# First layer of the experts in the straight code as plain float32 products, without rounded parts and remainders

## The chip, the cores and the metric

The kernel runs on one core of one Trainium2 chip. The metric is the time of one execution on the device in microseconds (us). The kernel before takes 1057.36 us in the median of three runs (1057.1 to 1057.6).

## The reference

One transformer layer on x of 8 sequences x 512 tokens x 128 channels, all float32: attention with 16 heads of 64, then a mixture of 16 experts, two for each token. The change lies in the experts alone, so only they stand here in full:

```python
x = x + attn(layernorm(x), wqkv, wo, q_norm_w, k_norm_w)     # unchanged
x2d = layernorm(x).reshape(4096, 128)
logits = x2d @ router_w.T + router_b                          # 16 experts
vals, idx = top_k(logits, 2); gates = softmax(vals)
capacity = ceil(1.25 * 4096 * 2 / 16)                         # 640 rows for each expert
slot = expert * capacity + position                           # rows beyond the capacity are dropped
packed = zeros(16 * 640 + 1, 128).at[slot].set(x_rep)[:-1].reshape(16, 640, 128)
h = gelu(einsum('ecd,edf->ecf', packed, w1) + b1)             # 128 -> 512: the first layer
expert_out = einsum('ecf,efd->ecd', h, w2) + b2               # 512 -> 128: the second layer
out = (expert_out[slot] * gate).sum over the two experts of a token
x = x + out
```

## The kernel before

The program has two parts. The attention part (up to about 860 us of the span) also computes the router and sends the normalized rows of all sequences but the last to their slots in `packed`, a buffer in device memory. The function `experts` is the second part, straight code with no loop on the chip. Its five instruction streams are written out by hand and meet by semaphores.

Before the first product GpSimd sends the last sequence's rows, eight indirect scatters (line 118). TensorE meanwhile runs six products (line 1311) that nobody reads. SyncE then loads the rows of experts 0 and 1 from `packed` into `xe` (640 rows of 128 channels and one number, the row's goal).

For each expert of 640 rows:

- `slots_in`: TensorE transposes the five tiles of `xe` into `bank_x` (line 1275).
- `slots_out`: VectorE copies the goals (line 1171), then makes `xeT_hi`, the transposed rows rounded to the format float32r (lines 1172 and 1173), and `xeT_lo`, the remainder (lines 1175 and 1176).
- `split_w1`: VectorE makes `w1_hi` and `w1_lo` in the same way from the expert's first-layer weights `w1` (lines 1183 and 1185). The listings and the trace call them `w_hi` and `w_lo`, since they leave numbers out of names.
- `hidden`: TensorE computes the first layer in four chunks of 128 hidden channels. A chunk is two halves of 320 rows in `bank_h`, each the sum of three products (line 1290): w_hi x xeT_hi, w_hi x xeT_lo and w_lo x xeT_hi.
- ScalarE adds the bias and takes gelu of the chunk's 640 columns into `hT` (line 1257). `bank_h` holds two chunks, so a chunk waits for the activation of the one two before it.
- `outputs`: TensorE computes the second layer from `hT` and `w2` in plain float32: five tiles of 128 rows, each four products that sum into `bank_y` (line 1304; line 1321 for the last expert).
- `add_bias`: VectorE adds b2 into `ye` (line 1223), in two parts of two and three tiles; GpSimd scatters these to `results` (line 1153).

TensorE's order in one turn of the loop over e is: hidden(e) chunks 0 and 1, outputs(e-1) tiles 0 and 1, hidden(e) chunks 2 and 3, slots_in(e+1), outputs(e-1) tiles 2 to 4. In this text a turn is one such pass, and a pair is two chunks of `hidden`.

`w1`, `w2` and `xe` each have two buffers. SyncE's queue issues for each e: the first-layer weights of expert e+2 when `s_w1s` says that VectorE has split those of expert e; the second-layer weights of e+1 when both parts of `ye` of e-1 are done (`s_ye`); and the rows of e+2 when `s_xT` says that the transposed rows of expert e are copied. After the last expert SyncE loads the results by token, VectorE and ScalarE weight and add them, and SyncE stores the output.

Of the kernel before, what the change touches and what calls it, by code (L numbers as in the profile page):

```python
# [1025 lines left out]
def experts(nc, x, xn2, scatter_at, routed, w1, w2, b1, b2, ident, s_mark, s_at, s_rows, s_scat, s_routed, s_w1, s_w2, s_b,  # L1026
# [7 lines left out]
    with ExitStack() as ctx:  # L1034
# [19 lines left out]
        w1_hi = sb("w1_hi", [P, 2, F], F32R)  # L1054
        w1_lo = sb("w1_lo", [P, 2, F], F32R)
        xeT_hi = sb("xeT_hi", [P, 2, CAP], F32R)
        xeT_lo = sb("xeT_lo", [P, 2, CAP], F32R)
# [15 lines left out]
        s_xhi = sem("s_xhi")  # L1073
        s_w1hi = sem("s_w1hi")
        s_w1s = sem("s_w1s")
# [21 lines left out]
        with nc.Block() as block:  # L1097

            @block.sync
            def _(sp):  # L1100
# [12 lines left out]
                for e in range(E - 1):  # L1113
                    if e + 2 < E:
                        sp.wait_ge(s_w1s, e + 1)
                        load_w1(e + 2, e % 2)
                    if e > 0:
                        sp.wait_ge(s_ye, ye_count(e - 1, 1))
                        load_w2(e + 1, (e + 1) % 2)
                    if e + 2 < E:  # L1120
                        sp.wait_ge(s_xT, e + 1)
                        load_slots(e + 2, e % 2)
# [35 lines left out]
            def _(dve):  # L1158
# [9 lines left out]
                def slots_out(e, par):  # L1168

                    dve.wait_ge(s_xTp, e + 1)  # L1170
                    v.tensor_copy(goals[:, e, :], xe[:, par, :, C:ROW].rearrange("p j a -> p (j a)")).then_inc(s_goals, 1)
                    v.tensor_copy(xeT_hi[:, par, 0:512], bank_x[:, 0, :])
                    v.tensor_copy(xeT_hi[:, par, 512:CAP], bank_x[:, 1, 0:CAP - 512]).then_inc(s_xhi, 1)
                    dve.wait_ge(s_xhi, e + 1)
                    v.tensor_tensor(out=xeT_lo[:, par, 0:512], in0=bank_x[:, 0, :], in1=xeT_hi[:, par, 0:512], op=ALU.subtract)
                    v.tensor_tensor(out=xeT_lo[:, par, 512:CAP], in0=bank_x[:, 1, 0:CAP - 512],
                                    in1=xeT_hi[:, par, 512:CAP], op=ALU.subtract).then_inc(s_xT, 1)

                def split_w1(e, par):
                    if e > 1:  # L1180
                        dve.wait_ge(s_hp, e * 4 - 4)
                    dve.wait_ge(s_w1[par], e * 8 + (16 - 8 * par))
                    v.tensor_copy(w1_hi[:, par, :], w1[:, par, :]).then_inc(s_w1hi, 1)
                    dve.wait_ge(s_w1hi, e + 1)
                    v.tensor_tensor(out=w1_lo[:, par, :], in0=w1[:, par, :], in1=w1_hi[:, par, :],
                                    op=ALU.subtract).then_inc(s_w1s, 1)
# [3 lines left out]
                split_w1(0, 0)  # L1190
                slots_out(0, 0)
                split_w1(1, 1)
# [34 lines left out]
                for e in range(2, E):  # L1227
                    split_w1(e, e % 2)
                    add_bias(e - 2, e % 2, 0)
                    slots_out(e, e % 2)  # L1230
                    add_bias(e - 2, e % 2, 1)
# [36 lines left out]
            def _(pe):  # L1268
# [9 lines left out]
                def hidden(e, par, chunks):  # L1278

                    if 0 in chunks:  # L1280
                        pe.wait_ge(s_xT, e + 1)
                        pe.wait_ge(s_w1s, e + 1)
                    for c in chunks:
# [3 lines left out]
                        for hf in range(2):  # L1287
                            cols = slice(hf * HALF, (hf + 1) * HALF)
                            for a, b in ((w1_hi, xeT_hi), (w1_hi, xeT_lo), (w1_lo, xeT_hi)):
                                last = t.matmul(bank_h[:, c % 2, hf, 0:HALF], a[:, par, chunk], b[:, par, cols],  # L1290
                                                start=(b is xeT_hi and a is w1_hi), stop=(a is w1_lo))
# [98 lines left out]
```

## Time and profile before

| | us |
|---|---|
| median of three runs | 1057.36 |
| lowest, highest | 1057.1, 1057.6 |
| profiled execution, whole | 1055.64 |
| its span, first to last instruction | 1053.9 |
| TensorE busy | 971.2 |
| VectorE busy | 767.0 |
| GpSimd busy | 713.2 |
| ScalarE busy | 684.1 |
| first hidden product of the experts begins | 884.10 |
| last second-layer product begins | 1024.6 |

The profile shows one execution. Times inside it count from the first instruction. Products that follow each other overlap in the trace: the distance between the starts of two records is what a product costs in the stream, and its duration is longer, since it holds the way through the array. A window is a stretch of the span, and the granted clock is the share of TensorE's 2.4 GHz that the chip grants there (0.50 is 1.2 GHz).

### The profile page before, as it was taken

The numbers are of one execution on the slowest core, as the hardware profiler recorded it, in microseconds if no ns is written. First come the engines' busy times: TensorE is split into PE (matmuls) and PEld (weight loads), VectorE is DVE, ScalarE is ACT, GpSimd is POOL, SyncE is SP. The second block draws the span as 40 slices with busy tenths as digits, with TensorE's granted clock in tenths as the row PEclk, the third lists the DMA queues.
The fourth block names the chain that finished last, engine by engine and source line by source line (L and its number), as shares of the span: only waits on it lengthen the run. The fifth ranks groups of instructions, "written<-read, shape, count | busy, mean of one in ns | idle before, by whom it ended". The sixth has DMA issues, their size and how long they took to land. (4 is left out here: it accounts for less than half of the span.)

```text
span 1053.9 us, 19296 instructions
## 1 busy us (share of the span) xinstructions
PE 971.2 (92%) x6486; PEld 684.4 (65%) x6486; DVE 767.0 (73%) x2238; ACT 684.1 (65%) x1731; POOL 713.2 (68%) x614
## 2 busy tenths in 40 slices
PE   2869999999999999999999999999999867999980
PEld 2546676667666766676667666666766545999980
DVE  4658878877888788878888888798789643444435
ACT  4548867886878687858886878688678612333323
POOL 4757776787777777877887788778877612555561
PEclk9789999999999999999999999999999987999995
DMA  4950000010000000000100000000100102444417
GB/s 152 322 161 22 22 32 11 25 36 29 27 24 27 29 26 24 33 23 26 36 27 27 26 26 27 29 24 28 36 19 25 43 12 69 119 122 134 132 55 249
DMA packets 62242, 60.98 MB, mean 58 GB/s; under 512 B 11143, under 2 KB 46254, under 8 KB 61888
## 3 DMA queue, kind: packets, MB, share of 16 engines
q1 hardware_dynamic: 57536, 52.12, 15.7%
q0 software_dynamic: 4608, 7.62, 2.2%
q8 instruction: 52, 0.85, 0.3%
q14 instruction: 46, 0.38, 0.1%
HBM read 40.26 MB, written 21.31 MB: 58 GB/s over the span
## 5 line engine op out<-in xcount | busy, mean ns | idle before, releaser
L620 DVE CUSTOM_DVE_ANT_0 bank_s<-bank_s,hidden 128x128 f32<-128x128 f32 (+3 forms) x512 | 239.7, 510 | 94.0 <-PE bank_s L880 93.5
L741 ACT ACTIVATE prob<-bank_s,negm 128x128 f32<-128x128 f32 (+3 forms) x512 | 263.3, 523 | 10.0 <-DVE negm L620 10.0
L451 POOL TENSOR_TENSOR swp<-sc,sinw 128x512 f32<-128x512 f32 x128 | 162.3, 1289 | 107.2 <-DVE sc L693 107.2
L880 PE MATMUL bank_s<-qkT 64*128 64x128 f32 (+3 forms) x1024 | 209.0, 485 | 0.0
L430 POOL TENSOR_TENSOR rot<-rot,swp 128x512 f32<-128x512 f32 x128 | 171.7, 1362 | 45.4 <-DVE rot L655 44.1
L921 PE MATMUL bank_t<-ident,prob 128*128 128x128 f32 x1280 | 189.9, 279 | 4.9 <-DVE probT L599 4.0
L444 POOL TENSOR_TENSOR rstd<-ssv,half 128x16 f32<-128x16 f32 x64 | 186.8, 2919 | 5.0
L764 ACT ACTIVATE raw<-bank_m 128x384 f32<-128x384 f32 x248 | 121.5, 490 | 98.7 <-PE bank_m L902 98.6
L921 PEld LDWEIGHTS bank_t<-ident,prob 128*128 128x128 f32 x1280 | 143.2, 141 | 35.7 <-DVE probT L599 20.5
L942 PE MATMUL bank_o<-probT,raw 128*64 128x512 f32 (+3 forms) x1024 | 154.1, 444 | 7.6 <-DVE outT L609 7.0
L942 PEld LDWEIGHTS bank_o<-probT,raw 128*64 128x64 f32 x1024 | 68.8, 138 | 106.8 <-issue 89.2
L1153 POOL DMA_INDIRECT results<-ye,goal x80 | 79.8, 998 | 75.0 <-DVE ye L1223 59.8
L771 ACT ACTIVATE qkT<-bank_m 128x512 f32<-128x512 f32 x128 | 76.9, 601 | 67.4 <-PE bank_m L966 67.1
L880 PEld LDWEIGHTS bank_s<-qkT 64*128 64x128 f32 x1024 | 77.9, 186 | 53.3 <-issue 32.4
L900 PE MATMUL bank_m<-w_hi,xnT_hi 128*128 128x384 f32 x248 | 109.1, 440 | 1.2 <-ACT raw L764 1.2
L599 DVE COPY probT<-bank_t 128x512 f32<-128x512 f32 (+1 forms) x128 | 105.1, 821 | 3.4 <-PE bank_t L921 3.4
L741 ACT ACTIVATION_READ_ACCUMULATOR prob<-bank_s,negm 128x1 f32 x512 | 104.6, 204 | 0.0
L1257 ACT ACTIVATE hT<-bank_h,b 128x640 f32<-128x640 f32 x64 | 50.9, 795 | 81.2 <-PE bank_h L1290 78.6
L966 PEld LDWEIGHTS bank_m<-ident,rot 128*128 128x128 f32 x512 | 58.2, 144 | 61.3 <-issue 43.4
L966 PE MATMUL bank_m<-ident,rot 128*128 128x128 f32 x512 | 81.4, 283 | 11.9 <-POOL rot L430 10.3
L118 POOL DMA_INDIRECT packed<-xn,scatter_at x64 | 71.3, 1115 | 23.9 <-issue 23.5
L655 DVE TENSOR_TENSOR rot<-sc,cosw 128x512 f32<-128x512 f32 x128 | 86.8, 718 | 0.0
(138 smaller groups left out, 1595.9 us busy)
## 6 DMA issues: line engine op xcount, KB each, us to landing
invT<-inverse SPq DMA_DIRECT2D x128, 128.0 KB, 2.8
w<-in_w SPq DMA_DIRECT2D x32, 256.0 KB, 2.9
packed<-empty SPq DMA_DIRECT2D x10, 516.0 KB, 5.8
xe<-packed SPq DMA_DIRECT2D x16, 322.5 KB, 3.6
results<-empty SPq DMA_DIRECT2D x8, 512.0 KB, 6.7
inverse<-rinvT SPq DMA_DIRECT2D x256, 1.0 KB
rows<-results SPq DMA_DIRECT2D x16, 256.0 KB, 5.3
x<-in_x SPq DMA_DIRECT2D x8, 256.0 KB, 2.8
```

The costliest lines, as they stand in the source:

```text
L430: g.tensor_tensor(out=rot[:, half_tiles, :], in0=rot[:, half_tiles, :], in1=swp[:, half_tiles, :], op=ALU.add).then_inc(s_rope, 1)
L444: g.tensor_tensor(out=rstd[:, :], in0=ssv[:, :], in1=half[:, 0:1].to_broadcast([P, 16]), op=ALU.pow).then_inc(s_rstd, 1)
L451: last = g.tensor_tensor(out=dst[:, :, :, lo:lo + D // 2], in0=src[:, :, :, hi:hi + D // 2], in1=tab[:, :, None, lo:lo + D // 2].to_broadc ...
L599: v.tensor_copy(probT[:, :, 0:r + 1, r * P:(r + 1) * P], bank_t[:, :, 0:(r + 1) * P].rearrange("p h (j k) -> p h j k", k=P)).then_inc(s_pr ...
L620: v.tensor_tensor_reduce(out=bank_s[:, q % 2, h, 0:(q + 1) * P], in0=bank_s[:, q % 2, h, 0:(q + 1) * P], in1=hidden[:, T - (q + 1) * P:T], ...
L741: return a.activation(prob_tile(h, q), bank_s[:, q % 2, h, 0:(q + 1) * P], ACT.Exp, scale=-1.0, bias=negm[:, q, h:h + 1], accum_out=psums[ ...
L764: a.activation(raw[:, step.slot(2), i, :], projection_bank(n, i, bank_s, bank_m), ACT.Copy).then_inc(s_raw, 1)
L880: last = t.matmul(bank_s[:, q % 2, h, 0:keys], qkT[D * h:D * h + D, par, 0, q * P:keys], qkT[D * h:D * h + D, par, 1, 0:keys], start=True, ...
L900: t.matmul(bank, xnT_hi[:, tokens], w_hi[:, p, :], start=True, stop=False)
L921: last = t.transpose(bank_t[:, h, j * P:(j + 1) * P], prob[:, h, PROB_OFF[r] + j * P:PROB_OFF[r] + (j + 1) * P], ident[:, :])
L942: last = t.matmul(bank_o[D * h:D * h + D, j * P:T], raw[:, step.slot(-1), j, 2 * P + D * h:2 * P + D * h + D], probT[:, h, j, j * P:T], st ...
L966: last = t.transpose(bank_m[:, (2 * a + i) * P:(2 * a + i + 1) * P], rot[:, 2 * w + i, a * P:(a + 1) * P], ident[:, :])
```

## The change

The first layer of each expert is computed by one plain float32 product for each chunk and half, instead of three of the rounded format. `w1_hi`, `w1_lo`, `xeT_hi` and `xeT_lo` go, with the operations that made them. `xeT` holds the transposed rows as they are, and the weights are read from `w1` where the load put them. Two waits change with that. TensorE waits for the load of `w1` itself ahead of each expert's chunk 0. And SyncE may overwrite a buffer of `w1` only after the last product of `hidden` that reads it, so its wait for the split (`s_w1s`) becomes a wait for the four chunks of expert e (`s_hp`).

```diff
-        w1_hi = sb("w1_hi", [P, 2, F], F32R)
-        w1_lo = sb("w1_lo", [P, 2, F], F32R)
-        xeT_hi = sb("xeT_hi", [P, 2, CAP], F32R)
-        xeT_lo = sb("xeT_lo", [P, 2, CAP], F32R)
+        xeT = sb("xeT", [P, 2, CAP])
...
                     if e + 2 < E:
-                        sp.wait_ge(s_w1s, e + 1)
+                        sp.wait_ge(s_hp, e * FC + FC)
                         load_w1(e + 2, e % 2)
...
                     v.tensor_copy(goals[:, e, :], xe[:, par, :, C:ROW].rearrange("p j a -> p (j a)")).then_inc(s_goals, 1)
-                    v.tensor_copy(xeT_hi[:, par, 0:512], bank_x[:, 0, :])
-                    v.tensor_copy(xeT_hi[:, par, 512:CAP], bank_x[:, 1, 0:CAP - 512]).then_inc(s_xhi, 1)
-                    dve.wait_ge(s_xhi, e + 1)
-                    v.tensor_tensor(out=xeT_lo[:, par, 0:512], in0=bank_x[:, 0, :], in1=xeT_hi[:, par, 0:512], op=ALU.subtract)
-                    v.tensor_tensor(out=xeT_lo[:, par, 512:CAP], in0=bank_x[:, 1, 0:CAP - 512],
-                                    in1=xeT_hi[:, par, 512:CAP], op=ALU.subtract).then_inc(s_xT, 1)
-
-                def split_w1(e, par):
-                    if e > 1:
-                        dve.wait_ge(s_hp, e * 4 - 4)
-                    dve.wait_ge(s_w1[par], e * 8 + (16 - 8 * par))
-                    v.tensor_copy(w1_hi[:, par, :], w1[:, par, :]).then_inc(s_w1hi, 1)
-                    dve.wait_ge(s_w1hi, e + 1)
-                    v.tensor_tensor(out=w1_lo[:, par, :], in0=w1[:, par, :], in1=w1_hi[:, par, :],
-                                    op=ALU.subtract).then_inc(s_w1s, 1)
+                    v.tensor_copy(xeT[:, par, 0:512], bank_x[:, 0, :])
+                    v.tensor_copy(xeT[:, par, 512:CAP], bank_x[:, 1, 0:CAP - 512]).then_inc(s_xT, 1)
...
-                split_w1(0, 0)
                 slots_out(0, 0)
-                split_w1(1, 1)
                 slots_out(1, 1)
...
                 for e in range(2, E):
-                    split_w1(e, e % 2)
                     add_bias(e - 2, e % 2, 0)
...
                     if 0 in chunks:
                         pe.wait_ge(s_xT, e + 1)
-                        pe.wait_ge(s_w1s, e + 1)
+                        pe.wait_ge(s_w1[par], e * 8 + (16 - 8 * par))
...
-                            for a, b in ((w1_hi, xeT_hi), (w1_hi, xeT_lo), (w1_lo, xeT_hi)):
-                                last = t.matmul(bank_h[:, c % 2, hf, 0:HALF], a[:, par, chunk], b[:, par, cols],
-                                                start=(b is xeT_hi and a is w1_hi), stop=(a is w1_lo))
+                            last = t.matmul(bank_h[:, c % 2, hf, 0:HALF], w1[:, par, chunk], xeT[:, par, cols],
+                                            start=True, stop=True)
                         last.then_inc(s_hp, 1)
```

On TensorE, the end of one turn and the first chunk of the next stand before as follows (x12 counts products as written; the last entries of a row name the semaphores waited for):

```order
L1275 MATMUL bank_x<-ident,xe 128x128 [waits s_xT,s_xe0]
L1275 MATMUL bank_x<-ident,xe 128x128 x4
L1304 MATMUL bank_y<-w,hT 128x128 x12
L1290 MATMUL bank_h<-xeT_hi,w_hi 128x320 [waits s_h,s_w1s,s_xT]
L1290 MATMUL bank_h<-xeT_lo,w_hi 128x320
L1290 MATMUL bank_h<-xeT_hi,w_lo 128x320
L1290 MATMUL bank_h<-xeT_hi,w_hi 128x320
L1290 MATMUL bank_h<-xeT_lo,w_hi 128x320
L1290 MATMUL bank_h<-xeT_hi,w_lo 128x320
```

The same place of TensorE in the changed kernel:

```order
L1253 MATMUL bank_x<-ident,xe 128x128 [waits s_xT,s_xe0]
L1253 MATMUL bank_x<-ident,xe 128x128 x4
L1281 MATMUL bank_y<-w,hT 128x128 x12
L1267 MATMUL bank_h<-xeT,w 128x320 [waits s_h,s_w1_0,s_xT]
L1267 MATMUL bank_h<-xeT,w 128x320
```

Six products of a chunk have become two, and the wait for the split weights has become one for their load. Nothing else moves in TensorE's order.

On VectorE, the beginning of its stream in `experts` stands before as follows:

```order
L1189 TENSOR_TENSOR gap<-routed 128x32 [waits s_routed]
L1183 CAST w_hi<-w 128x512 [waits s_w1_0]
L1185 TENSOR_TENSOR w_lo<-w,w_hi 128x512 [waits s_w1hi]
L1171 CAST goals<-xe 128x5 [waits s_xTp]
L1172 CAST xeT_hi<-bank_x 128x512
L1173 CAST xeT_hi<-bank_x 128x128
L1175 TENSOR_TENSOR xeT_lo<-bank_x,xeT_hi 128x512 [waits s_xhi]
L1176 TENSOR_TENSOR xeT_lo<-bank_x,xeT_hi 128x128
```

And in the changed kernel:

```order
L1170 TENSOR_TENSOR gap<-routed 128x32 [waits s_routed]
L1165 CAST goals<-xe 128x5 [waits s_xTp]
L1166 COPY xeT<-bank_x 128x512
L1167 COPY xeT<-bank_x 128x128
```

The split of the weights ahead of the goals is gone, and the two subtractions behind the copies.

On SyncE, the loads of the first turns stand in the same order in both kernels. Before:

```order
L1102 DMA xe<-packed 128x5x129 [waits s_scat]
L1102 DMA xe<-packed 128x5x129
L1105 DMA w<-in_w 128x512 [waits s_w1s]
L1102 DMA xe<-packed 128x5x129 [waits s_xT]
L1105 DMA w<-in_w 128x512 [waits s_w1s]
L1108 DMA w<-in_w 128x4x128 [waits s_ye]
```

And in the changed kernel:

```order
L1096 DMA xe<-packed 128x5x129 [waits s_scat]
L1096 DMA xe<-packed 128x5x129
L1099 DMA w<-in_w 128x512 [waits s_hp]
L1096 DMA xe<-packed 128x5x129 [waits s_xT]
L1099 DMA w<-in_w 128x512 [waits s_hp]
L1102 DMA w<-in_w 128x4x128 [waits s_ye]
```

Only what the loads of the first-layer weights wait for has moved: from VectorE's split to TensorE's products.

## Rows read from the trace of the kernel before

**Rows 1.** The page's busy times: us, share of the span, instructions.
```profile
PE 971.2 (92%) x6486; PEld 684.4 (65%) x6486; DVE 767.0 (73%) x2238; ACT 684.1 (65%) x1731; POOL 713.2 (68%) x614
```

**Rows 2.** Windows: length, busy us of PE, PEld, DVE, ACT, POOL; clock, DMA.
```profile
892.60:901.13 8.53, 8.53 (x71) 8.52 (x70) 4.44 (x12) 3.06 (x4) 2.17 (x3) 1.00 0.05 16
...
950.00:1018.00 68.00, 68.00 (x552) 67.95 (x552) 30.49 (x78) 24.33 (x32) 39.89 (x41) 1.00 0.39 119
```

**Rows 3.** Timeline of TensorE, one turn: start us, us, engine, line, records.
```profile
899.29 0.39 PE L1290 MATMUL bank_h<-xeT_hi,w_hi 128*128 128x320 f32 x1
899.52 0.30 PE L1290 MATMUL bank_h<-xeT_lo,w_hi 128*128 128x320 f32 x1
...
901.13 1.95 PE L1304 MATMUL bank_y<-w,hT 128*128 128x128 f32 x16
902.84 0.39 PE L1290 MATMUL bank_h<-xeT_hi,w_hi 128*128 128x320 f32 x1
...
904.68 0.71 PE L1275 MATMUL bank_x<-ident,xe 128*128 128x128 f32 x5
905.23 2.84 PE L1304 MATMUL bank_y<-w,hT 128*128 128x128 f32 x24
907.82 0.39 PE L1290 MATMUL bank_h<-xeT_hi,w_hi 128*128 128x320 f32 x1
```

**Rows 4.** Plain float32 products: a group of lines, and the keep-awake work's timeline.
```profile
L1304 PE MATMUL bank_y<-w,hT 128*128 128x128 f32 x600 | 71.8, 275 | 0.0
...
853.41 4.46 PE L846 MATMUL bank_t<-wo,ident 128*128 128x512 f32 x10
```

**Rows 5.** TensorE's timeline at the two late transposes.
```profile
921.64 0.31 PE L1290 MATMUL bank_h<-xeT_hi,w_lo 128*128 128x320 f32 x1
923.02 0.76 PE L1275 MATMUL bank_x<-ident,xe 128*128 128x128 f32 x5 [1.07 <-DMA xe<-packed]
...
940.70 0.76 PE L1275 MATMUL bank_x<-ident,xe 128*128 128x128 f32 x5 [0.31 <-DMA xe<-packed]
```

**Rows 6.** SyncE's timeline, a turn's first record and the DMA issues (KB, us to landing).
```profile
916.39 0.39 PE L1290 MATMUL bank_h<-xeT_hi,w_hi 128*128 128x320 f32 x1
...
917.26 0.37 SPq L1108 DMA_DIRECT2D w<-in_w  x1
917.67 0.51 SPq L1102 DMA_DIRECT2D xe<-packed  x1
918.23 0.52 SPq L1105 DMA_DIRECT2D w<-in_w  x1
...
w<-in_w SPq DMA_DIRECT2D x32, 256.0 KB, 2.9
...
xe<-packed SPq DMA_DIRECT2D x16, 322.5 KB, 3.6
```

**Rows 7.** Timeline of all engines at the start of the experts.
```profile
866.35 0.69 DVE L1185 TENSOR_TENSOR w_lo<-w,w_hi 128x512 fp32r<-128x512 f32 x1
866.59 1.36 POOL L118 DMA_INDIRECT packed<-xn,scatter_at  x1 [9.25 <-issue]
868.26 0.97 POOL L118 DMA_INDIRECT packed<-xn,scatter_at  x1 [0.30 <-issue]
...
883.16 0.69 DVE L1175 TENSOR_TENSOR xeT_lo<-bank_x,xeT_hi 128x512 fp32r<-128x512 f32 x1
...
884.10 0.64 PE L1290 MATMUL bank_h<-xeT_hi,w_hi 128*128 128x320 f32 x1 [1.98 <-DVE xeT_lo L1176]
...
886.15 1.28 ACT L1257 ACT_TABLE_LOAD   x1 [19.91 <-PE bank_h L1290]
...
892.61 1.95 PE L1304 MATMUL bank_y<-w,hT 128*128 128x128 f32 x16
```

**Rows 8.** Timeline at the end of the stage.
```profile
1021.78 0.97 POOL L1153 DMA_INDIRECT results<-ye,goal  x1 [1.91 <-DVE ye L1223]
```

**Rows 9.** Windows around the changes of the clock (the clock stands before the DMA share).
```profile
874.00:875.00 1.00, 1.00 (x3) 0.48 (x2) 0.00 (x0) 0.00 (x0) 0.70 (x2) 0.55 0.11 34
...
888.40:888.80 0.40, 0.40 (x4) 0.40 (x3) 0.40 (x2) 0.05 (x1) 0.00 (x0) 0.80 0.01 5
```

More of the change, by code:

```diff
@@ L1072, in experts @@
         s_xT = sem("s_xT")
-        s_xhi = sem("s_xhi")
-        s_w1hi = sem("s_w1hi")
-        s_w1s = sem("s_w1s")
         s_hp = sem("s_hp")
```

## The prediction

> **What bounds the kernel now.** I start with the busy shares: TensorE is busy 92% of the span, no other engine over 73% [rows 1]. That is an average over stages, so the experts' stage, the only one that the change touches, is read by itself. In the windows between 892.6 and 1018 us TensorE is busy 8.53 of 8.53 us in one turn and 68.00 of 68.00 us in eight, at the full granted clock (1.00, 2.4 GHz), while VectorE is busy about half of the time and ScalarE about a third [rows 2]. Then I read the order of TensorE's work in one turn of the experts' loop, from 899.29 to 907.82 us: two groups of 12 rounded products, 16 and 24 records of the second layer, 5 transposes, with no gap [rows 3]. So in this stage each ns of TensorE's stream is a ns of time, and what VectorE does is worth nothing except where TensorE waits for it. There are only two kinds of such places. Two times the transposes come late because the rows of the expert are not there yet [rows 5], and at the start of the stage everything is one chain: GpSimd's scatters, the load of the rows, transposes, VectorE's copies, first product [rows 7].
>
> **What a product costs before.** One turn computes four chunks of the hidden layer, in two pairs. A pair is 2 chunks x 2 halves x 3 rounded products = 12 records of 128x320. It runs from 899.29 to 901.13: 1.84 us. The second pair runs from 902.84 to 904.68: 1.84 us again [rows 3]. Inside, the distance between records is 0.147 us, except the first one behind the second layer, which takes 0.23.
>
> **What a plain float32 product costs.** This is the step on which all hangs. The second layer is already plain float32: 300 products in fifteen experts (20 for each) leave 600 records [rows 4], so the hardware makes two passes of each. In the turn of rows 3, 24 such passes of 128 columns take 907.82 - 905.23 = 2.59 us, 0.108 us each. The other size in the trace is the keep-awake work of line 846: five products of 512 columns, ten records in 4.46 us [rows 4]; less the length of the last record (592 ns, the trace's figure for these) that is 3.87 us for nine distances, 0.430 us each. Between the two sizes the cost grows by (0.430 - 0.108) / 384 = 0.84 ns a column. For 320 columns I take 0.108 + 192 x 0.00084 = 0.269 us a pass. A pair is now 2 x 2 products x 2 passes = 8 passes: **2.15 us against 1.84**. The change drops a third kind of work but pays eight long passes for twelve short ones: **+0.31 us a pair**.
> How many pairs count: from 892.61 us, where the second layer of the first expert begins, the loop holds one more pair of the second expert, two in each of thirteen turns, and two of the last expert: 29. Sum **29 x 0.31 = +9.0 us**. All 29 stand ahead of the last second-layer products of expert 14, on which the end hangs: their bias addition releases the scatter of 1021.78, and from there GpSimd sends at its own pace [rows 8], the same before and after.
> Bounds. Below: only the cost per column (0.00084 x 320 = 0.268), 2.144 us a pair, +8.8. Above: each of the 29 blocks also keeps the 0.083 us that a first record of the present blocks costs more than the others; that belongs to a change of format behind the second layer, and the new blocks have no such change, so I put it at nothing, but 29 x 0.083 = 2.4 stays as the end: +11.4.
>
> **What VectorE no longer does.** Each expert loses two operations on the weights and two on the rows, each long one 0.69 us [rows 7]. In the full-speed turns nobody waits for them: +0. The copies of the transposed rows still end well ahead: the transposes end about 2.6 us before the next expert's first product.
>
> **The loads.** SyncE issues, in this order, for each turn: first-layer weights of the expert after next, second-layer weights of the next, rows of the one after next. Before, the first weights wait for VectorE's splitting, which is long done, so they leave right behind the rows, and three transfers run together: the rows issued at 917.67 have the second-layer weights 0.4 us ahead and the first-layer weights 0.6 us behind [rows 6]. Now the first-layer weights wait for the last hidden product of the expert whose buffer they take. That product ends before the turn's remaining transposes and second-layer passes (0.55 + 2.59 us, rows 3) and before the bias addition which releases the other two. So the new wait, though it stands ahead of two other loads in SyncE's queue, ends over 3 us before theirs, and a transfer of 2.9 us in the median [rows 6] is mostly out of the way when the rows' transfer begins. The weights themselves have a whole turn left. In the first turn the new wait does hold back the rows of expert 2 (issued at about 890 now, when four chunks are done); with the median landing of 3.6 us [rows 6] they are there at about 894, and the transposes want them at about 896.
> The late transposes lose 1.23 us (921.64 + 0.147 to 923.02) and, by the same 0.16 over the idle time that the row shows (1.07 there, 0.31 here), 0.47 us: 1.70 together [rows 5]. The transposes are wanted 904.68 - 899.29 = 5.39 us after the turn begins; now 2.15 + 1.71 + 2.15 = 6.0. The worst row landed 922.97 - 916.39 = 6.6 us after the turn began, so by itself it would still be 0.6 late; with less traffic beside it, less. I take **-1.5 us**, between -1.7 and -1.1.
>
> **The start of the stage.** (a) The first scatter takes 1.36 us where its followers take 0.97 [rows 7]. While it runs, VectorE subtracts the rounded weights (866.35 to 867.04), which goes. No row proves that the two belong together, so 0 to -0.4; I take -0.4, since the other seven of this series, with VectorE idle, are at 0.97. The Trainium skill (SBUF — State Buffer, section "SBUF: two separate sides") says that a VectorE operation with two SBUF inputs and a GpSimd operation that reads SBUF shut each other out for the whole instruction; by it the 0.4 us are a gain, and without it none. (b) The first hidden product waits for two copies and two subtractions; the subtractions go, a chain from 883.16 to just before 884.10 [rows 7] that with the wait for the copies ahead is 1.0 long: -1.0. TensorE so begins at 882.7 instead of 884.10. (c) But it begins at half clock: the granted clock is 1.2 GHz and comes back to 2.4 at 888.5, 4.4 us after the first product [rows 9]. Six chunks (24 passes of 0.269) and five transposes are 7.0 us at full speed, and every us at half clock adds half a us. If the clock comes back 4.4 us after the first product again, they end at 882.7 + 7.0 + 2.2 = 891.9; if at 888.5 again, at 882.7 + 7.0 + 2.9 = 892.6. Before they end at 892.61. So -0.7 to 0; I take **-0.35**, the middle. Without (a) it is +0.2 at worst.
>
> **Sum**: 9.0 - 1.5 - 0.35 = +7.1 us. The profiled execution took 1055.64 us (span 1053.9), so its like would take 1062.7 (span 1061.0). The median of the runs is 1057.36, 1.7 above the profiled one; I add the difference to the median: **1064.5 us**, slower by 0.7%.
>
> **Rivals.** *Passes dearer than interpolated* (0.13): the switch cost stays at each block. For it: only two sizes stand in the trace, and each rounded record of 320 columns costs 14 ns more than 320/2.4 = 133. Against it: both plain sizes lie within 4 ns of two columns' time per column. +9.5, 1066.9; up to 1068.5.
> *The clock comes back earlier* (0.12): TensorE is now busy from 882.7 instead of 884.1, and if this lifts the clock some 3 us sooner, the table load (1.28 us at 886.15, rows 7) and the activations become the pace; I work out about 891.4 for the end of the six chunks, -1.2 instead of -0.35: +6.3, 1063.7. For the warm-up products begun at 869.55 the clock came at about 874.9, 5.3 us later, for the experts after 4.4 [rows 7, 9]: the delay isn't fixed. The Trainium skill (TensorE: Matmul & The Clock Gate, section "What's actually happening") says that the gate's watch runs freely and doesn't start with the work; the two delays agree.
> *A new wait for rows or weights* (0.04): the weights' transfer, issued later, still runs when the rows are asked for and pushes each landing by its own 2.9 us. A turn would then wait 1.3 (issue) + 5.3 + 2.9 - 6.0 = 3.5 us, fourteen times: +49 and the 7.1, 1113. The order of the waits above speaks against it; it decides only if the hidden products end less than 2.9 us before the bias addition, and they end over 3 us before.
> *Faster* (0.02): one pass instead of two for a product of 320 columns. Then a pair is 1.08 us, 29 x (1.08 - 1.84) = -22, less 1.9: 1033. It decides where the eight passes of a pair take under 1.84 us, 0.23 each. Against it: 600 records for 300 products of the same format, and ten for five.
> *Within 0.2%* (0.04): gains at the start and in the waits that I don't see eat 5 of the 7 us. All gains that rows show sum to 2.9.
>
> **How the numbers follow.** The forecast has 0.65. Low end: 8.8 - 1.7 - 1.2 = +5.9, and half a us more for what runs differ: 1062.4. High end: 11.4 - 1.1 + 0.2 = +10.5 and the same again: 1068.5. 0.2% (2.1 us) is about what a measurement of this kernel can tell from no change. Slower by more: 0.65 + 0.13 + 0.12 + 0.04 = 0.94; same 0.04; faster 0.02.
>
> **What would show it.** Records of the first layer: 256 of 128x320, about 0.269 us apart; a pair 2.15 us, a turn 9.15 instead of 8.53. No late transposes, or one of some tenths. First scatter 0.97 us; first hidden product near 882.7. From the stage's end on, the same lengths, about 7 us later. I would be wrong if passes are not at 0.267 to 0.272 us, if TensorE has new gaps ahead of transposes or first products of an expert, or if the granted clock leaves 1.00 inside the loop.

## The result, and the profile after

The changed kernel takes 1068.24 us in the median of four runs (1066.89 to 1069.2), against 1057.23 us (1056.25 to 1057.6) for the kernel before in runs beside it: ratio 1.0106, 95% interval 1.0093 to 1.0118. That is +11.0 us where +7.1 was forecast. The sign was right and the time lies within the range, at its upper edge.

The page of the changed kernel. TensorE is busy 13.5 us longer than in [rows 1], with 128 records fewer. VectorE has lost 31 us, and that bought nothing that the total shows:

```profile
PE 984.7 (92%) x6358; PEld 676.2 (63%) x6358; DVE 736.0 (69%) x2174; ACT 684.0 (64%) x1731; POOL 710.8 (67%) x614
```

The groups of lines of the first and second layer. 256 records of 128 products: two passes each, as the step on the second layer had read from [rows 4].

```profile
L1267 PE MATMUL bank_h<-xeT,w 128*128 128x320 f32 x256 | 76.6, 444 | 1.1 <-DVE xeT L1167 1.1
L1281 PE MATMUL bank_y<-w,hT 128*128 128x128 f32 x600 | 71.9, 275 | 0.0
```

The timeline of TensorE over one turn, the one that answers to [rows 3]:

```profile
900.77 2.32 PE L1267 MATMUL bank_h<-xeT,w 128*128 128x320 f32 x8
902.93 1.95 PE L1281 MATMUL bank_y<-w,hT 128*128 128x128 f32 x16
904.71 2.32 PE L1267 MATMUL bank_h<-xeT,w 128*128 128x320 f32 x8
906.87 0.71 PE L1253 MATMUL bank_x<-ident,xe 128*128 128x128 f32 x5
907.41 2.85 PE L1281 MATMUL bank_y<-w,hT 128*128 128x128 f32 x24
910.09 2.32 PE L1267 MATMUL bank_h<-xeT,w 128*128 128x320 f32 x8
```

Read the distances between starts. A pair takes 902.93 - 900.77 = 2.16 us, as forecast. But the 16 passes of the second layer behind it take 904.71 - 902.93 = 1.78 us, where 902.84 - 901.13 = 1.71 stand in [rows 3], and the 24 passes take 2.68 instead of 2.59. Nobody changed these products. The turn is 9.32 us, not the 9.15 of the forecast and not the 8.53 of before.

The windows say that nothing else fills it. TensorE is busy 9.32 of 9.32 us at full clock, and VectorE 2.02 (4.44 in [rows 2]):

```profile
900.77:910.09 9.32, 9.32 (x63) 8.01 (x62) 2.02 (x6) 3.17 (x4) 4.86 (x5) 1.00 0.38 113
950.00:1018.00 68.00, 67.27 (x442) 57.22 (x441) 14.14 (x42) 22.75 (x29) 34.98 (x36) 1.00 0.43 123
```

The 0.73 us that are missing in the second window are late rows again. The timeline at the three late transposes:

```profile
969.96 2.32 PE L1267 MATMUL bank_h<-xeT,w 128*128 128x320 f32 x8
972.29 0.77 PE L1253 MATMUL bank_x<-ident,xe 128*128 128x128 f32 x5
...
988.83 2.32 PE L1267 MATMUL bank_h<-xeT,w 128*128 128x320 f32 x8
991.87 0.77 PE L1253 MATMUL bank_x<-ident,xe 128*128 128x128 f32 x5 [0.71 <-DMA xe<-packed]
...
1010.74 0.77 PE L1253 MATMUL bank_x<-ident,xe 128*128 128x128 f32 x5
```

The chain of waits, in order of time (start us, us, what), at the longest of them:

```profile
986.09 5.73 DMA xe<-packed
```

A pair of 2.16 us begins at 988.83, so the transposes could have begun at 990.99: 0.88 us late. The other two are 0.17 late: 1.22 us in all, where the two of [rows 5] lost 1.70.

The timeline of the start of the stage, which answers to [rows 7]:

```profile
865.78 0.17 DVE L589 TENSOR_TENSOR scatter_at<-slot,over 128x8 uint32<-128x8 f32 x1
...
867.23 1.04 POOL L118 DMA_INDIRECT packed<-xn,scatter_at  x1 [9.24 <-issue]
868.58 0.98 POOL L118 DMA_INDIRECT packed<-xn,scatter_at  x1 [0.30 <-issue]
...
883.54 2.50 PE L1267 MATMUL bank_h<-xeT,w 128*128 128x320 f32 x4 [1.05 <-DVE xeT L1167]
...
893.61 1.95 PE L1281 MATMUL bank_y<-w,hT 128*128 128x128 f32 x16
```

And the windows in which the clock comes back, which answer to [rows 9]:

```profile
888.80:889.20 0.40, 0.40 (x2) 0.20 (x2) 0.33 (x3) 0.00 (x0) 0.00 (x0) 0.50 0.00 0
889.20:889.60 0.40, 0.40 (x3) 0.32 (x2) 0.33 (x3) 0.32 (x1) 0.00 (x0) 0.89 0.00 0
```

The first scatter takes 1.04 us instead of 1.36. The first product waits for two copies and no subtraction. But the clock is back at about 889.25, which is 5.7 us after the first product, not the 4.4 of before.

To compare starts, I count from the row that writes `scatter_at`, since the attention part ahead of it ends at another time in each execution (865.13 before, 865.78 here) and the change doesn't touch it. To the first second-layer record it takes 892.61 - 865.13 = 27.48 us before and 893.61 - 865.78 = 27.83 us after. From there to the last group of second-layer products it takes 131.21 us before (to 1023.82) and 142.08 after (to 1035.69). So the profiled spans, 12.5 us apart, differ by 0.65 ahead of the stage, 0.35 at its start, 10.87 in the loop and 0.63 behind it. The first and the last are not the change's, and the medians are 11.0 apart.

### The profile page after: what moved, and what is told of

Its sections match the earlier page's. It is cut to its first block and busy times, and to the rows that moved or that the text cites. A ratio compares the mean times of both kernels' runs of the same rounds, so it can differ in the third digit from the quotient of the medians.

```text
span 1066.4 us, 18962 instructions
## 1 busy us (share of the span) xinstructions
PE 984.7 (92%) x6358; PEld 676.2 (63%) x6358; DVE 736.0 (69%) x2174; ACT 684.0 (64%) x1731; POOL 710.8 (67%) x614
## 5 line engine op out<-in xcount | busy, mean ns | idle before, releaser
L966 PE MATMUL bank_m<-ident,rot 128*128 128x128 f32 x512 | 81.6, 283 | 11.5 <-POOL rot L430 10.1
```

What stands on the lines that cost most here:

```text
L966: last = t.transpose(bank_m[:, (2 * a + i) * P:(2 * a + i + 1) * P], rot[:, 2 * w + i, a * P:(a + 1) * P], ident[:, :])
```

## The experiments

All are timed beside runs of the kernel before on the same chip. Ratios are to these, and "stage" is the time from the `scatter_at` row to the last group of second-layer products in the profiled execution (158.69 us before, 169.91 after).

### The changed kernel once more

No edit.

> The changed kernel itself once more, beside the next three on the same chip, since the three runs of before's and the changed kernel's neighbours came from different chips with medians of before between 1055.6 and 1057.2. By the trace: 29 pairs at 0.396 us more are +11.5, waits for rows 0.5 us less, the start about 0.4 us later: +10 to +12 us against before. If my forecast of +7.1 were right after all, the ratio would be 1.0067.

Measured: 1068.35 us against 1056.77, ratio 1.0106 (1.0090 to 1.0121). The effect repeats. The forecast's 1.0067 lies outside the interval, so its size was wrong by more than noise. The clock came back at another distance from the first product. These are the windows of this execution, whose first product is at 884.96:

```profile
888.40:888.80 0.40, 0.40 (x2) 0.26 (x2) 0.23 (x2) 0.40 (x1) 0.00 (x0) 0.50 0.00 0
888.80:889.20 0.40, 0.40 (x3) 0.26 (x2) 0.40 (x1) 0.39 (x2) 0.00 (x0) 0.86 0.00 0
```

That is 3.9 us, against 5.7 in the other execution of the same program.

### Only the products, with VectorE's work kept

```diff
 # the changed kernel, with split_w1 and the rows' remainder made as before
+    sp.wait_ge(s_w1s, e + 1)
     sp.wait_ge(s_hp, e * FC + FC)
...
-    v.tensor_copy(xeT[:, par, 512:CAP], ...).then_inc(s_xT, 1)
+    v.tensor_copy(xeT[:, par, 512:CAP], ...).then_inc(s_xhi, 1)
+    dve.wait_ge(s_xhi, e + 1)
+    v.tensor_tensor(out=xeT_lo[:, par, 0:512], in0=bank_x[:, 0, :], in1=xeT[:, par, 0:512], op=ALU.subtract)
...
+    split_w1(e, e % 2)
```

> The changed kernel with VectorE's whole work put back: the weights are still split and the rows' remainder is still made, the loads and TensorE wait for both, but the products stay plain float32 (the split parts are read by nobody). If the loss is TensorE's products alone, a turn of the loop stays at 9.32 us, and only the start of the stage is later: the subtractions (about 1.0 us) and the slower first scatter (0.3 us) come back, so 1.0 to 1.5 us over the changed kernel, near 1069.5. Rival: VectorE's removed work gave or took time in the loop too (through GpSimd's scatters or the loads); then a turn differs from 9.32 us by over 0.05.

TensorE waits for the rows' remainder here (through `s_xT`) and for the load of the weights. It doesn't wait for their split, though the expectation says so; only SyncE's loads do.

Measured: 1068.44 us against 1056.0, ratio 1.0107 (1.0090 to 1.0124). That is the changed kernel's ratio to within 0.0001. The medians lie 12.4 us apart, where 11.0 and 11.6 stand for the changed kernel, so the totals neither show the expected 1.0 to 1.5 us nor exclude them. In the trace the turns are the same 9.32 us:

```profile
922.12 1.95 PE L1304 MATMUL bank_y<-w,hT 128*128 128x128 f32 x16
923.90 2.32 PE L1290 MATMUL bank_h<-xeT,w 128*128 128x320 f32 x8
926.05 0.71 PE L1276 MATMUL bank_x<-ident,xe 128*128 128x128 f32 x5
926.60 2.84 PE L1304 MATMUL bank_y<-w,hT 128*128 128x128 f32 x24
929.28 2.32 PE L1290 MATMUL bank_h<-xeT,w 128*128 128x320 f32 x8
```

The start, from the same rows as before:

```profile
864.14 0.17 DVE L589 TENSOR_TENSOR scatter_at<-slot,over 128x8 uint32<-128x8 f32 x1
...
865.60 1.36 POOL L118 DMA_INDIRECT packed<-xn,scatter_at  x1 [9.24 <-issue]
...
893.74 1.95 PE L1304 MATMUL bank_y<-w,hT 128*128 128x128 f32 x16
```

The first scatter is back at 1.36 us and the start takes 29.60 us, 1.8 more than in the changed kernel's first execution. The clock came back 5.7 us after the first product in both. Of the 1.8 us, 0.3 are the scatter and 0.9 the longer wait for VectorE (1.97 against 1.05 us); most of the rest lies in the first transposes, which ran at half clock here (1.33 instead of 0.76 us). The loop takes 142.73 us, against 142.08 and 142.75 in the two executions of the changed kernel. So the whole loss in the loop is the products', and what VectorE no longer does counts only at the start.

### Only the load's wait

```diff
 # the kernel before
                         sp.wait_ge(s_w1s, e + 1)
+                        sp.wait_ge(s_hp, e * FC + FC)
                         load_w1(e + 2, e % 2)
```

> The kernel before with one line of the change: the load of the first-layer weights waits, on top of the split, for the four chunks of the expert whose buffer it takes. My prediction's step: the load leaves about 4 us ahead of the other two and no longer runs beside the rows' transfer, so the late transposes (1.7 us before) go: -0.5 to -1.7 us against before. Rival: the rows' landing doesn't depend on that load, the waits before the transposes stay as they are (in the changed kernel one landing took 5.73 us): 0 within 0.7 us. A loss of over 2 us would mean that the wait holds back rows or weights.

Measured: 1055.82 us against 1056.0, ratio 0.9997 (0.9988 to 1.0007): nothing. SyncE's timeline shows that the load did move as foreseen, about 4 us ahead of the other two. TensorE's shows that the waits for rows stayed:

```profile
913.56 0.34 SPq L1105 DMA_DIRECT2D w<-in_w  x1
917.70 0.37 SPq L1108 DMA_DIRECT2D w<-in_w  x1
918.11 0.51 SPq L1102 DMA_DIRECT2D xe<-packed  x1
...
923.45 0.77 PE L1276 MATMUL bank_x<-ident,xe 128*128 128x128 f32 x5 [1.06 <-DMA xe<-packed]
```

The landing takes 5.3 us here too, as long as in the turn of [rows 6], without the first-layer weights beside it (the second-layer weights still are). The loop takes 131.31 us, against 131.21. That part of my step falls: what is left of it in the changed kernel is that the transposes are wanted later.

### More changes of format in a turn, rounded and plain

```diff
 # both kernels, in the loop over e
-                    hidden(e, par, (0, 1))
-                    outputs(e - 1, 1 - par, (0, 1))
-                    hidden(e, par, (2, 3))
+                    hidden(e, par, (0,))
+                    outputs(e - 1, 1 - par, (0,))
+                    hidden(e, par, (1,))
+                    outputs(e - 1, 1 - par, (1,))
+                    hidden(e, par, (2,))
+                    outputs(e - 1, 1 - par, (2,))
+                    hidden(e, par, (3,))
                     slots_in(e + 1, 1 - par)
-                    outputs(e - 1, 1 - par, (2, 3, 4))
+                    outputs(e - 1, 1 - par, (3, 4))
```

With the rounded products:

> The kernel before with another order of the same products: in each turn chunk, tile, chunk, tile, chunk, tile, chunk, transposes, two tiles, so TensorE goes four times instead of twice from plain passes to rounded products. Theory A: nothing is paid for a change of format; a plain pass of 128 columns costs 0.1117 us throughout, and the 0.083 us of a first rounded record belong to the passes ahead of it. Then a turn stays at 8.53 us and the total at that of before. Theory B: each change costs 0.083 us, plain passes cost 0.108: a turn is 8.70 us, the total +2.3 us.

With the plain ones:

> The changed kernel in the same finer order, as the control: no product changes its format, only the number of columns changes four times a turn instead of twice. Both theories: a turn stays at 9.32 us, the total at about 1068. If a turn grows, the finer order costs something by itself, and the run in the finer order with rounded products must be read against this one.

Measured: rounded 1059.97 us, ratio 1.0039 (1.0025 to 1.0053); plain 1064.78 us, ratio 1.0084 (1.0067 to 1.0101). The rounded one is 4 us slower than before, more than either theory said, so the total alone would mislead. The plain one, the control, missed its expectation too: about 1068 us were expected. A piece of TensorE's timeline shows both what a change of format costs and what else happened:

```profile
922.05 1.05 PE L1304 MATMUL bank_y<-w,hT 128*128 128x128 f32 x8
922.86 0.39 PE L1290 MATMUL bank_h<-xeT_hi,w_hi 128*128 128x320 f32 x1
923.09 0.31 PE L1290 MATMUL bank_h<-xeT_lo,w_hi 128*128 128x320 f32 x1
...
923.83 0.71 PE L1275 MATMUL bank_x<-ident,xe 128*128 128x128 f32 x5
924.37 1.95 PE L1304 MATMUL bank_y<-w,hT 128*128 128x128 f32 x16
926.51 0.42 PE L1290 MATMUL bank_h<-xeT_hi,w_hi 128*128 128x320 f32 x1 [0.19 <-DVE xeT_lo L1176]
```

Eight plain passes ahead of a rounded product take 922.86 - 922.05 = 0.81 us; the plain version has 0.89 for the same eight:

```profile
927.69 1.05 PE L1281 MATMUL bank_y<-w,hT 128*128 128x128 f32 x8
928.58 1.24 PE L1267 MATMUL bank_h<-xeT,w 128*128 128x320 f32 x4
```

At 0.108 us a pass, as theory B has it, the eight would take 0.86. The missing 0.08 stand behind, in the distance of 0.23 after the first rounded record. Four changes a turn give it and take it four times: without the wait a turn would be 4 x 0.97 + 3 x 0.81 + 1.71 + 0.54 = 8.56 us, against 8.53 with two changes. So a change of format costs nothing (theory A), and a plain pass of 128 columns costs 0.89 / 8 = 0.112 us everywhere. What made this kernel slower is another wait: a turn is 8.99 us, since 16 passes instead of 24 stand between the transposes and the next expert's first product, and VectorE's chain up to the remainder (924.57 to 926.4) is 0.43 us longer than that cover. In the plain version the same order costs nothing, as VectorE's chain is two subtractions shorter. Here, and only here, VectorE's removed work pays in the loop.

The finer order also does something that neither theory had: the transposes stand 6.99 us behind the start of the plain version's turn (933.60 - 926.61), where they stood 6.10 behind it (906.87 - 900.77), and no transposes in its loop wait for rows any more:

```profile
900.00:960.00 60.00, 60.00 (x393) 51.45 (x393) 12.53 (x37) 20.75 (x27) 32.12 (x34) 1.00 0.42 120
```

That is most of the 2.3 us by which the control is faster than the changed kernel (ratio 1.0084 against 1.0106). The rounded version lost its waits for rows in the same way, so its 4 us are about 14 x 0.43 = 6 us of the new wait, less these.

### One product less

```diff
 # the kernel before; w_lo x xeT_hi is left out
-    for a, b in ((w1_hi, xeT_hi), (w1_hi, xeT_lo), (w1_lo, xeT_hi)):
+    for a, b in ((w1_hi, xeT_hi), (w1_hi, xeT_lo)):
...
-                        start=(b is xeT_hi and a is w1_hi), stop=(a is w1_lo))
+                        start=(b is xeT_hi and a is w1_hi), stop=(b is xeT_lo))
```

> The kernel before without the third product of each chunk and half (w_lo x xeT_hi is left out, so the first layer loses that part of its precision); everything else, VectorE's work too, stays. If TensorE's stream sets the time, each of the 8 products left out of a turn gives back its 0.147 us: a turn of 7.35 instead of 8.53 us. Rival: the rows' landing is the next bound: the transposes are then wanted 0.6 us earlier, and most turns wait for rows; a turn is then 7.6 to 7.9 us. Total: -17 us by the first, -10 to -14 by the second.

Measured: 1050.96 us against 1055.58, ratio 0.9949 (0.9934 to 0.9964). 128 products at 0.147 us are 18.8 us, and 4.6 came back, less than even the rival said. First the view of waits (engine and line that waited, for whom: us in total, times, longest), then the windows of one long wait and of what follows it:

```profile
PE bank_x L1275 <- DMA xe<-packed: 12.9, 13, 2.4
```

```profile
940.90:943.10 2.20, 0.28 (x3) 0.05 (x1) 0.00 (x0) 1.16 (x2) 1.71 (x2) 1.00 0.55 147
943.10:948.00 4.90, 4.90 (x30) 4.90 (x31) 1.85 (x5) 0.00 (x0) 1.20 (x2) 0.65 0.08 27
```

Thirteen of the transposes in the loop now wait for rows, 12.9 us in all. Behind this gap the granted clock is 0.65 in the mean of the next 4.9 us; in this execution it fell to half twice in the loop, at 943.4 and at 981.0 us, right behind the two longest waits (1.92 and 2.36 us). From the first second-layer record to the last group the loop takes 131.25 us in this execution, as long as the 131.21 of before: all that the products left there (116 of the 128, 17.1 us) went to waits and half clock. (This execution took 1052.77 us, 1.8 above the median of its runs. From the `scatter_at` row to the last group it is 1.3 us shorter than before, 157.37 against 158.69. So where the rest of the median's 4.6 us was gained is not shown.) TensorE is thus the bound by a small margin only, and right below it stand the landings. The same cut with the rows loaded earlier was not run.

### Rows loaded ahead of the weights

```diff
 # both kernels, SyncE
+                    if e + 2 < E:
+                        sp.wait_ge(s_xT, e + 1)
+                        load_slots(e + 2, e % 2)
                         ... load_w1(e + 2), then the wait for s_ye and load_w2(e + 1), as they are
-                    if e + 2 < E:
-                        sp.wait_ge(s_xT, e + 1)
-                        load_slots(e + 2, e % 2)
```

For the plain products:

> The changed kernel with SyncE's queue in another order: the rows of expert e+2 are issued ahead of both weights, as soon as the transposed rows of expert e are copied, over a turn before they are wanted. If the landings of 5 us and more are what makes transposes late, all waits for rows inside the loop go (1.2 us in the profiled execution of the changed kernel, more in others): -1 to -2.5 us against the changed kernel, every turn 9.32 us. Rival: a load issued earlier meets another transfer and lands as late: no difference.

For the rounded ones:

> The kernel before with the same order of loads (rows ahead of both weights). The waits before its transposes (1.7 us) go: -1 to -2.5 us against before, every turn 8.53 us. If it and the changed kernel both lose their waits, the difference between the two is the products' alone: 0.79 us a turn, 11.5 us for 29 pairs, less what the start gives.

Measured: plain 1065.21 us, ratio 1.0090 (1.0073 to 1.0106); rounded 1053.05 us, ratio 0.9975 (0.9966 to 0.9985). The first row below is the plain version's, the second the rounded one's; each from its own windows:

```profile
900.00:960.00 60.00, 60.00 (x392) 51.42 (x391) 12.54 (x37) 20.75 (x27) 32.29 (x34) 1.00 0.41 120
```

```profile
900.00:960.00 60.00, 60.00 (x487) 59.95 (x487) 27.57 (x70) 22.48 (x29) 35.38 (x36) 1.00 0.43 129
```

No wait for rows is left in the loop. The loads still leave at the same point of the turn, behind the second-layer weights, and still take up to 5.5 us, but they are wanted a turn later. The rounded version is faster than both kernels of the case. The plain one is 1.7 us faster than the changed kernel by the ratios (1.0090 against 1.0106), as expected, but the two intervals overlap. With the waits gone from both, the two are 12.2 us apart; their loops take 140.70 and 129.29 us, 11.4 apart, which are the products alone.

### The clock at the start

```diff
 # the changed kernel
-                for i in range(6):
+                for i in range(9):
                     t.matmul(bank_h[:, 1, 1, :], ident[:, :], x[:, 0:TPB, :]...)
```

> The changed kernel with nine instead of six keep-awake products ahead of the first rows (three more, 2.6 us of TensorE's idle time before the rows land). Theory: the start's step went wrong by the clock: the granted clock fell to half before the first product and came back 5.7 us after it, not 4.4. If TensorE stays busy nearly until the transposes, the clock stays at 2.4 GHz: the first six chunks take about 7.5 instead of 10.1 us, -2 to -2.5 us. Rival: three more products don't hold the clock, or the activations (0.79 us each behind a table load of 1.28) take over: under 1 us.

Measured: 1064.04 us, ratio 1.0078 (1.0061 to 1.0095). The windows from the first product on:

```profile
882.70:884.00 1.30, 1.22 (x5) 0.86 (x6) 0.02 (x1) 0.00 (x0) 0.00 (x0) 1.00 0.04 13
884.00:890.00 6.00, 5.40 (x23) 3.54 (x22) 3.53 (x16) 4.35 (x5) 0.00 (x0) 1.00 0.08 4
```

And the timeline of the start:

```profile
865.04 0.17 DVE L589 TENSOR_TENSOR scatter_at<-slot,over 128x8 uint32<-128x8 f32 x1
...
886.34 4.71 PE L1267 MATMUL bank_h<-xeT,w 128*128 128x320 f32 x16 [0.60 <-ACT hT L1235]
890.89 1.95 PE L1281 MATMUL bank_y<-w,hT 128*128 128x128 f32 x16
```

The clock stays at 1.00 and the start takes 890.89 - 865.04 = 25.85 us instead of 27.83. Of what half clock cost, 2.0 us come back, and a wait of 0.60 for the activations shows what is late next. (By the ratios it is 3 us; this execution had no late rows in the loop either.)

### The remainder's product last

```diff
 # the kernel before
-                        pe.wait_ge(s_xT, e + 1)
+                        pe.wait_ge(s_xhi, e + 1)
...
-    for hf in range(2):
-        for a, b in ((w1_hi, xeT_hi), (w1_hi, xeT_lo), (w1_lo, xeT_hi)):
+    for step, (a, b) in enumerate(((w1_hi, xeT_hi), (w1_lo, xeT_hi), (w1_hi, xeT_lo))):
+        if c == 0 and step == 2:
+            pe.wait_ge(s_xT, e + 1)
+        for hf in range(2):
```

> The kernel before with the three rounded products of a chunk in another order: both that read the rounded rows first, for both halves, the one with the rows' remainder last, and only it waits for the remainder. So the first product waits as little for VectorE as in the changed kernel (about 1.0 us less). Expected: the first product 1.0 us earlier; at half clock the four products ahead of the remainder take 1.07 us and cover VectorE's subtractions. -0.5 to -1.0 us against before. Rival: the clock comes back at the same time as before, so the earlier start is spent at half clock: -0.3 us, not to be told from nothing.

Measured: 1056.38 us against 1056.77, ratio 0.9996 (0.9986 to 1.0005). The first product waits 1.05 us for VectorE instead of 1.98, and the start in the trace takes 26.95 us against 27.48: 0.53 less, at the foot of what was expected. The clock came back about 5.1 us after the first product, against 4.4, so a part of the gain was spent at half clock, as the rival had it. The total can't tell either from nothing.

### All together

The edits of the last three headings on the kernel before; on the changed one those for the rows and the clock.

> The kernel before (three rounded products) with all three finds together: rows loaded ahead of both weights, the products with the remainder last, nine keep-awake products. Expected from the parts: -1.8 (waits for rows), -0.5 to -1.0 (first product), -1.5 to -2.5 (full clock at the start): -3.5 to -5 us against before, the fastest of all. Rival: the activations' chain (table load and 0.79 us a chunk) takes over at the start, so the second and third part are worth little together: -2 to -3 us.

> The changed kernel (plain products) with the rows loaded ahead of both weights and nine keep-awake products. Both waits and half clock are gone here too, so the distance to the rounded kernel with the same mends is the products alone: 29 pairs x 0.396 = 11.5 us in the loop, up to 12.5 with the first six chunks. Against before: +6.5 to +8.5 us.

Measured: rounded 1053.03 us, ratio 0.9963 (0.9950 to 0.9977); plain 1064.76 us, ratio 1.0076 (1.0062 to 1.0090). Both lie where they were expected, -3.7 and +8.0 us against the 1056.77 of before. But for the rounded one the sum hides that a part failed. Rows first alone had given 2.5 us, and of the two other edits, expected at 2 to 3.5, only about 1 shows, within the noise of the intervals. Its windows say why:

```profile
882.00:884.00 2.00, 0.78 (x6) 0.55 (x6) 1.00 (x4) 0.00 (x0) 0.00 (x0) 1.00 0.23 64
884.00:886.00 2.00, 1.94 (x8) 1.63 (x9) 1.87 (x4) 0.11 (x1) 0.00 (x0) 0.71 0.02 5
886.00:888.00 2.00, 2.00 (x10) 2.00 (x9) 1.05 (x4) 1.97 (x2) 0.00 (x0) 0.50 0.97 279
```

With the same nine products the clock fell after all, 0.8 us behind the first hidden product. TensorE had been idle for 1.73 us ahead of the first transposes here, and for 0.81 and 1.01 us in the two plain kernels, where the clock held (1.01 is the one of this heading); whether this decides it is not shown. Of the kernels that compute the whole first layer the fastest are thus the two rounded ones with the rows loaded first, and their intervals overlap. The two mended kernels are 1064.76 - 1053.03 = 11.7 us apart.

## Why the prediction was right, and where it was off

**The bound.** Right. TensorE fills the loop before and after, and with VectorE's work put back the turns stay at 9.32 us.

**The price of a pass of 320 columns.** Right: 2.15 us a pair were forecast from the two other sizes, 2.16 measured.

**The gain and loss of a pair.** This is the term that was mis-sized: +0.31 us a pair by the prediction, +0.396 measured, (9.32 - 8.53) / 2. I had the missing 0.083 us in hand. I had seen that a first rounded record is followed after 0.23 instead of 0.147 us, called it the price of a change of format, and left it in the 1.84 us of a pair; from the same rows I took 0.108 us for a plain pass of 128 columns. Both readings were one mistake. The 0.083 belong to the passes ahead: a rounded product's record begins that much early, so the plain passes look short and the pair looks long. The finer order with rounded products shows it (0.81 and 0.89 us for the same eight passes, no gain or loss over a turn). In the changed kernel no rounded product follows, the second layer shows its whole 0.112 us a pass, and each of the 29 blocks costs 0.083 more than I counted: 2.4 us. The upper bound and the rival on dearer passes had this size, for another reason: it is not that the new blocks keep a cost, it is that the old pair cost 1.76 and not 1.84. Sum in the loop: 29 x 0.396 = 11.5, not 9.0. That the measured time still lies in the range is luck in part: the high end held the 2.4 us for a reason that the runs refute, and the time used it up. (The low end is mis-added, too: 1057.36 + 5.9 - 0.5 is 1062.8, not 1062.4. Nothing hangs on it.)

**The loads.** Half right. The new wait in SyncE's queue holds nothing back, as said, and costs nothing (ratio 0.9997 alone). But the late rows don't come from the first-layer load beside them, and the term of -1.5 us was -0.5 in the profiled execution: 1.22 us are lost instead of 1.70. In the other execution of the changed kernel it was nothing: the loop takes 142.75 us, 2.05 above the 140.70 without waits, and before it took 1.92 above the 129.29. The landing of 5.73 us is longer than any in the trace before.

**The start.** (a) was right: the first scatter takes 1.03 or 1.04 us in each profiled kernel without the weights' split, and 1.36 or 1.37 in each with it, also where the split was put back beside the plain products. The rule of the Trainium skill (SBUF — State Buffer, section "SBUF: two separate sides"), that a VectorE operation with two SBUF inputs and a GpSimd operation that reads SBUF shut each other out, agrees. (b) was right: TensorE waits 1.05 instead of 1.98 us behind the transposes. (c) was off: the clock came back 5.7 us after the first product, and 3.9 in the other execution, so the term was +0.35 and -0.05 (27.83 and 27.43 against 27.48) and not -0.35. By the rows, the removed work gave 0.32 us at the scatter and 0.93 at the wait, near the 1.4 forecast. From the first product to the first second-layer record it then takes 10.07 us and 9.28 in the two executions, against 8.51 before: the plain products, dearer still at half clock, took the gain back, in the first execution together with the later clock.

**Sum.** 11.5 - 0.5 + 0.35 = +11.35 us against the 10.87 + 0.35 = 11.22 of the traces and 11.0 of the medians.

**The rivals.** The new wait for rows or weights, one pass instead of two, and a gain that eats the loss did not come. *Passes dearer than interpolated* added 2.4 us, the right size, with the wrong cause: the passes cost what was forecast. The clock came back earlier in one execution and later in the other.

Open: why some landings of rows take over 5 us and others 3 is not settled; the first-layer load beside them isn't the cause. The second-layer load and GpSimd's scatters, which run beside them too, were not taken away in any run. Nor is it settled when exactly nine keep-awake products hold the clock.

## What to carry to other kernels

Two kinds of product side by side are best priced over a whole turn, or each from a stretch of its own kind. A distance across the seam between two kinds may give to one what belongs to the other, and 0.083 us at 29 seams, 2.4 us, were over half of the forecast's error of 3.9. For a float32 product of 320 columns, three rounded products (3 x 0.147 = 0.44 us) are cheaper than the plain one (0.54), as long as VectorE has time to split the operands under cover. And where a load is late by tenths in a few turns, issuing it a turn earlier was worth more (2.5 us) than taking one load from beside it (0.2 us, within the noise).

## What the runs showed of the hardware that I had not expected

- At full clock a plain float32 product's pass takes 0.112 us for 128 columns, 0.27 for 320 and 0.43 for 512 (two passes for each product); a rounded product of 320 columns takes 0.147 us, and going from one kind to the other costs nothing.
- In one program the granted clock came back 3.9 us after the first product in one execution and 5.7 in another, and nine keep-awake products held it through the start in two kernels but not in the third. The Trainium skill (TensorE: Matmul & The Clock Gate, section "What's actually happening") has the gate's watch run freely, which agrees.
- Taking 18.8 us of products out of a stream that was busy all the time gave back 4.6 us in the median and nothing in the profiled loop: thirteen waits for rows of 12.9 us together came in their place, and the clock fell to half twice.
